# A Mamba block with a mixture of experts on one core: softplus shared between ScalarE and GpSimd, the state copies on ScalarE, and a new table of steps

## Chip, cores and metric

The kernel runs on one NeuronCore of one Trainium2 chip. The metric is the device time of one execution in microseconds (us). The kernel before was timed three times: 2372.17, 2373.80 and 2380.85 us, median 2373.8.

## What is computed

The input is `x`, 4 sequences of 1024 tokens with 256 features. Every token is normalised; the result goes into two branches, and their sum is added to `x`. All of it is float32.

```python
xn = layernorm(x)
out = x + mamba(xn, fwd) + flip(mamba(flip(xn), bwd)) + moe(xn)

def mamba(x, ...):                         # E = 512 channels, N = 16 states each
    xi, z = split(x @ in_w)
    xi    = silu(conv4(xi) + conv_b)       # causal, 4 taps, per channel
    dt, Bm, Cm = split(xi @ xproj_w)
    delta = softplus(dt @ dt_w + dt_b)
    h     = exp(delta * A) * h + (delta * xi) * Bm     # along the 1024 tokens
    y     = sum over states of h * Cm
    return ((y + xi * Dp) * silu(z)) @ out_w

def moe(x, ...):                           # 8 experts, the best 2 per token, capacity 1280
    h = silu(xb @ w1) * (xb @ w2)          # xb: the rows gathered for one expert
    out[tokens] += weight * (h @ w3)
```

Softplus is computed as max(v, 0) + ln(1 + exp(-|v|)).

## The kernel before

**Rounds and units.** After a preamble (layernorm, routing, the first four tiles) the kernel goes through 4 sequences of 4 *units*. A unit is one direction on half a sequence (512 tokens), and it has 4 *rounds*, each of which handles 4 of the 16 states: 64 rounds in all. Beside the scan of its own unit, a round also carries one 128-token tile of the next unit's preparation (`pro`: in-projection, convolution, B, C and delta), one tile of the previous unit's finish (`epi`: the gate with z, the out-projection) and 160 rows of one expert. The first unit has no finish beside it, the last one no preparation; 56 rounds have both.

**Slots.** A round has 16 slots, `s` = 0 to 15, one for each state block n = s // 4 and channel block e = s % 4. In a slot

- ScalarE makes the decay exp(delta * A) into PSUM (L1030, `decay`), at most two ahead of the scans;
- GpSimd makes delta*xi*B for two slots at a time (L718, `product`, eight in a round, two buffers);
- VectorE runs the recurrence over 512 tokens (L1718, *scan s*), and then adds one block of 128 tokens, times C, to y (L1731, *add s*);
- TensorE turns a block of states so that tokens lie on partitions (L1389, *turn s*). Turn s works for add s. It waits for add s-2, since there are two PSUM banks, and every fourth one waits for the scan of its last channel block.

**Tables.** All other steps are hung into the slots by the four tables `PE_AT`, `ACT_AT`, `DVE_AT` and `POOL_AT` (L77 to L82); a negative number is a slot of the round before, one of 16 or more a slot of the round after. GpSimd's numbers count products (0 to 7). Each engine runs its own list in order and waits on semaphores, so a step that is early in one list holds up all that stands behind it.

**The steps that the change touches.** TensorE computes v = dt @ dt_w + dt_b into the PSUM bank `ps_q` (L1217). ScalarE computes |v|, exp(-|v|) and ln(1 + ...) into `sp` (L855, L860, L864). VectorE takes max(v, 0) from `ps_q` and adds `sp` in one instruction (L1618, `delta`), which counts `d_done`. The bank is then free for z of the finishing unit (L1245, `z_in`), which waits for `d_done`. GpSimd multiplies delta and xi (L622, `make_du`, two halves) and copies three small things: the last column of a state block for the next unit (L675, `save`, four in a round; the scan after the next block waits for it) and the halo of three columns of the convolution (L613, `move_halo`). GpSimd also multiplies the expert's gate (L639) and the gate of y with z (L630, `gate_y`; TensorE's L1265 turns its result), and issues the gathering and adding DMAs (L683, L693, L701).

Of the kernel before, what the change touches and what calls it, by code (L numbers as in the profile page):

```python
# [78 lines left out]
ACT_AT = dict(zlast=4, xi=-5, conv=(-3, 0), tanh=1, proj=5, c=6, abs=7, softplus=7, log=8, y=20, z=9, turn=13,
              out=16, slots=5, gate=(9, 10, 13, 15), half=(9, 10, 13, 15), down=22, rows=23, third=9, logset=3)  # L80
DVE_AT = dict(zlast=5, u2=2, delta=7, z=9, up=(8, 12, 14, 16))
POOL_AT = dict(halo=3, du=(5, 7), gated=6, hidden=(5, 7, 8, 9), gather=-6, accum=9, scatter=12)  # L82


def mixed_block(nc, x, ln_g, ln_b, routerT, w12T, w3T, mamba, const, out):

    ctx = ExitStack()
    with ctx:
# [509 lines left out]
        def _(eng):  # L598
# [123 lines left out]
            def iteration(before, now, after):  # L722
                if now and isinstance(now.q, int) and now.q == 0:
                    held(du_done, 2 * now.g + 2 * TT)
                for j in range(2 * NPI):
# [2 lines left out]
                    if j == 0 and before:
                        save(before, NPI - 1)
                    if j in (3, 5, 7) and now:  # L730
                        save(now, (j - 3) // 2)
# [1092 lines left out]
```

## Time and profile before

| | |
|---|---|
| median of three runs | 2373.8 us |
| the profiled execution, as timed | 2376.66 us |
| its span in the trace | 2375.0 us |
| busy: TensorE, VectorE, GpSimd, ScalarE | 2205.7, 2152.5, 2058.7, 1641.5 us |
| one round in the middle (turn 9 at 1032.65 to turn 9 at 1066.79) | 34.14 us |
| granted TensorE clock of the execution | 0.973 (1.00 from 290 to 1100 us) |

Four engines work on one round at the same time and none of them is idle for long, so shares of busy time do not say which one sets the time of a round. That is read from who waits for whom inside a round: the time lines of the engines between two z steps, each with the idle time ahead of an instruction and what ended it.

### The profile page before, as it was taken

Reading aid. Unit: us, or ns where it says so; the run is one execution under the profiler, and the core shown is the slowest. Engines: PE = TensorE matmul, PEld = TensorE weight load, DVE = VectorE, ACT = ScalarE, POOL = GpSimd, SP = SyncE. Lnnn points to the kernel's source line nnn. Section 1 sums busy time; section 2 is a strip of 40 time slices with the busy share of each in tenths; the row PEclk is TensorE's granted clock in tenths of the full one; section 3 lists DMA queues with packets and bytes.
Section 4 is the critical chain, followed back from the end, with each engine's and each line's share of the span. In section 5 each row is a group of like instructions: output and inputs, shape, how many; then the busy total and the mean of one; then the engine's idle time right before and its main releaser. Section 6 shows DMA issues by size and latency. Waiting matters only on the chain.

```text
span 2375.0 us, 59103 instructions
## 1 busy us (share of the span) xinstructions
PE 2205.7 (93%) x16144; PEld 2028.5 (85%) x16144; DVE 2152.5 (91%) x2862; ACT 1641.5 (69%) x3169; POOL 2058.7 (87%) x1672
## 2 busy tenths in 40 slices
PE   6658899999999999999999999999999999999887
PEld 5558889889988998889888988988898898889776
DVE  7329999999999999999998999999999999999996
ACT  6546777777777777777776777777777777777553
POOL 0758899999999999989898998999999999999985
PEclk8659999999999999999999999999999999999999
DMA  5551212323222232223222222222223222211311
GB/s 191 104 192 60 81 46 52 90 54 79 69 65 65 48 96 52 65 72 85 70 48 71 51 79 72 65 77 60 72 54 89 52 78 72 65 42 36 90 40 20
DMA packets 117366, 170.44 MB, mean 72 GB/s; under 512 B 29171, under 2 KB 104819, under 8 KB 108853
## 3 DMA queue, kind: packets, MB, share of 16 engines
q1 hardware_dynamic: 87412, 138.01, 18.0%
q0 software_dynamic: 29696, 29.45, 9.0%
q8 instruction: 108, 1.77, 0.3%
q14 instruction: 150, 1.22, 0.2%
HBM read 137.56 MB, written 34.03 MB: 72 GB/s over the span
## 4 chain that ended last, share of the span: by engine, by line
PE 51%; DVE 16%; issue 15%; POOL 9%; ACT 6%; DMA 1%; DVEq 1%; ACTq 1%; POOLq 0%; SPq 0%
PE ps_m L1303 12%; PE ps_hT L1389 11%; DVE hy L1718 9%; PE ps_m L1316 9%; PE ps_x L1196 6%; POOL bm L718 6%; DVE hy L1731 4%; PE ps_q L1273 4%; PE ps_x L1206 2%; PE ps_q L1232 2%; DVE tg L1645 1%; POOL out L693 1%; PE ps_q L1265 1%; ACT ps_a L1030 1%; ACT th L864 1%
## 5 line engine op out<-in xcount | busy, mean ns | idle before, releaser
L1731 DVE SCALAR_TENSOR_TENSOR hy<-ps_hT,c_t,hy 128x512 f32<-128x512 f32 x1024 | 744.4, 727 | 48.4 <-PE ps_hT L1389 47.2
L718 POOL TENSOR_TENSOR bm<-duT,big 128x1024 f32<-128x1024 f32 x256 | 666.6, 2605 | 8.6 <-DVE hy L1718 5.2
L718 POOL TENSOR_TENSOR bm<-big 128x1024 f32<-128x1024 f32 x256 | 663.9, 2594 | 6.8 <-DVE hy L1718 3.4
L1389 PE MATMUL ps_hT<-cst,hy 128*128 128x128 f32 x4096 | 630.3, 277 | 38.9 <-DVE hy L1718 35.3
L1303 PE MATMUL ps_m<-xbT,wmoe 128*128 128x160 f32 x4096 | 624.9, 301 | 10.3 <-ACT gs L913 6.1
L1718 DVE TENSOR_TENSOR_SCAN hy<-ps_a,state,bm 128x512 f32<-128x512 f32 x480 | 611.3, 1274 | 4.5 <-ACT ps_a L1030 2.5
L1718 DVE TENSOR_TENSOR_SCAN hy<-ps_a,bm 128x512 f32<-128x512 f32 x480 | 581.8, 1213 | 28.2 <-POOL bm L718 18.2
L1303 PEld LDWEIGHTS ps_m<-xbT,wmoe 128*128 128x128 f32 x4096 | 573.6, 191 | 17.5 <-issue 13.0
L1389 PEld LDWEIGHTS ps_hT<-cst,hy 128*128 128x128 f32 x4096 | 479.8, 142 | 115.2 <-issue 78.2
L1030 ACT ACTIVATE ps_a<-big,negA 128x512 f32<-128x512 f32 x480 | 327.6, 691 | 94.8 <-DVE hy L1718 92.5
L1030 ACT ACTIVATE ps_a<-dT,negA 128x512 f32<-128x512 f32 x480 | 327.1, 691 | 63.3 <-DVE hy L1718 57.1
L1316 PE MATMUL ps_m<-hm,wmoe 128*128 128x160 f32 x2048 | 300.3, 299 | 1.9 <-POOL hm L639 1.9
L639 POOL TENSOR_TENSOR hm<-tg,gs 128x320 f32<-128x320 f32 x256 | 285.5, 1115 | 16.0 <-DVE tg L1645 8.3
L1316 PEld LDWEIGHTS ps_m<-hm,wmoe 128*128 128x128 f32 x2048 | 282.1, 190 | 2.7 <-POOL hm L639 2.6
L693 POOL DMA_INDIRECT out<-ybr,to_row x128 | 190.6, 1489 | 75.6 <-issue 68.2
L1196 PE MATMUL ps_x<-xi,taps 128*128 128x128 f32 x1536 | 200.9, 283 | 12.5 <-ACT ps_x L824 12.5
L1196 PEld LDWEIGHTS ps_x<-xi,taps 128*128 128x128 f32 x1536 | 191.0, 199 | 13.8 <-ACT ps_x L824 10.5
L907 ACT ACTIVATE tg<-ps_m 128x320 f32<-128x320 f32 x256 | 113.1, 442 | 104.3 <-PE ps_m L1303 103.0
L675 POOL COPY state<-hy 128x4 f32<-128x4 f32 (+1 forms) x256 | 108.6, 424 | 76.5 <-DVE hy L1718 76.5
L683 POOL DMA_INDIRECT xbr<-xf_d,from_row x128 | 123.1, 962 | 49.5 <-issue 37.1
L832 ACT ACTIVATE th<-ps_x 128x512 f32<-128x512 f32 x64 | 38.2, 597 | 183.1 <-PE ps_x L1196 183.1
L1245 PE MATMUL ps_q<-in_w,xnE 128*128 128x512 f32 x240 | 117.0, 610 | 28.7 <-issue 28.7
(158 smaller groups left out, 2962.2 us busy)
## 6 DMA issues: line engine op xcount, KB each, us to landing
big<-bT_d SPq DMA_DIRECT2D x64, 1024.0 KB, 5.0
wmoe<-in_w12T SPq DMA_DIRECT2D x64, 256.0 KB, 3.5
wmoe<-in_w3T SPq DMA_DIRECT2D x64, 128.0 KB, 3.4
xnP<-xnT_d SPq DMA_DIRECT2D x64, 128.0 KB, 4.5
xnE<-xnT_d SPq DMA_DIRECT2D x60, 128.0 KB, 2.1
out<-ygT POOLq DMA_DIRECT2D x60, 128.0 KB, 3.2
taps<-taps_d SPq DMA_DIRECT2D x8, 768.0 KB, 4.4
big<-in_x SPq DMA_DIRECT2D x8, 512.0 KB, 5.5
```

Source lines behind the costliest of these rows:

```text
L639: eng.tensor_tensor(hm[:, 2 * i:2 * i + 2, :].rearrange("p f c -> p (f c)"), tu[i % 2][:], gs[i % 2][:], ALU.mult).then_inc(hm_done, 1)
L683: eng.indirect_dma_start(xbr[:, j, :], None, xf_d, bass.IndirectOffsetOnAxis(ap=from_row[:, j, 0:1], axis=0)).then_inc(xb_in, 16)
L693: eng.indirect_dma_start(out, bass.IndirectOffsetOnAxis(ap=to_row[:, j, 0:1], axis=0), ybr[:, j * D:(j + 1) * D], None, bounds_check=TOKEN ...
L718: eng.tensor_tensor(bm[j % 2][:], duT[it.uu % 2][:, 2 * half:2 * half + 2, :], bbc[:, bass.ds(it.q % 2, 1), n, :].broadcast_to([P, 2, H]), ...
L1030: eng.activation((ps_x if third else ps_a[s % 2])[:, :], dT[it.uu % 2][:, e, :], ACT.Exp, scale=negA[DIR[it.uu]][:, bass.ds(it.q * NPI + n ...
L1196: ins = eng.matmul(ps_x[:, e * P:(e + 1) * P], taps[:, e * HALO + k, :], xi[:, e, off:off + P], start=False, stop=(k == HALO - 1), skip_gr ...
L1245: ins = eng.matmul(ps_q[:, :], xnE[:, k, :], in_w[d][:, k, E:2 * E], start=(k == 0), stop=(k == KD - 1))
L1303: ins = eng.matmul(ps_m[up][:, f * CH:(f + 1) * CH], w12[w][:, k, c0:c0 + P], xbT[:, k, :], start=(k == 0), stop=(k == KD - 1))
L1316: ins = eng.matmul(ps_m[0][:, k * CH:(k + 1) * CH], w3[w][:, f, k * P:(k + 1) * P], hm[:, f, :], start=(f == 0), stop=(f == FB - 1))
L1389: ins = eng.transpose(ps_hT[tt % 2][:, e * P:(e + 1) * P], h[n % 2][:, e, tt * P:(tt + 1) * P], ident)
L1718: eng.tensor_tensor_scan(h[n % 2][:, e, flip], ex_of(s)[:, flip], bm[s // 2 % 2][:, e % 2, flip], init, ALU.mult, ALU.add)\
L1731: eng.scalar_tensor_tensor(out=y[par][:, tt, :], in0=ps_hT[tt % 2][:, :], scalar=c_t[par][:, tt, bass.ds(it.q * NPI + n, 1)], in1=y[par][: ...
```

## The change

Softplus's last step is split. ScalarE writes max(v, 0) from `ps_q` straight into the delta tile (`relu_v`, counting the new semaphore `v_max`), and GpSimd adds `sp` to it in place (`add_delta`, counting `d_done`). VectorE's `delta` remains only for the four tiles of the preamble. `z_in` now waits for `v_max` in place of `d_done`. `save` and `move_halo` become ScalarE instructions, and `tanh_conv` gets a wait for `d_done` of the round before, because `sp` lies in the same tile as its output. The tables of steps are new.

```diff
-PE_AT = dict(zlast=3, xi=-6, conv=(-1, 0), proj=3, v=6, c=5, y=17, z=8, turn=13, out=(15, 15), slots=1,
-             gate=(7, 9, 12, 14), up=(7, 11, 14, 15), down=(18, 18, 20, 20), rows=22)
...
+PE_AT = dict(zlast=3, xi=-7, conv=(-1, 0), proj=3, v=6, c=4, y=17, z=9, turn=13, out=(15, 15), slots=1,
+             gate=(8, 10, 12, 15), up=(7, 11, 14, 15), down=(19, 19, 20, 20), rows=22)
+ACT_AT = dict(halo=5, save=(6, 12, 15, 17), zlast=4, xi=-4, conv=(-4, -2), tanh=2, proj=5, c=6, abs=7, relu=9,
+              softplus=8, log=8, y=19, z=10, turn=13, out=16, slots=2, gate=(10, 11, 14, 17),
+              half=(10, 11, 13, 16), down=22, rows=23, third=8, logset=4)
+DVE_AT = dict(zlast=5, u2=2, z=10, up=(9, 11, 13, 16))
+POOL_AT = dict(delta=6, halo=8, du=(7, 7), gated=6, hidden=(6, 8, 9, 9), gather=-6, accum=9, scatter=12)
...
+            def add_delta(uu, q, ps):
+
+                held(sp_step, ps * 3 + 3)
+                held(v_max, ps - (TT - 1))
+                part = bass.ds(pro_tt(uu, q) * P, P)
+                eng.tensor_tensor(dT[uu % 2][:, :, part], dT[uu % 2][:, :, part], sp[:], ALU.add).then_inc(d_done, 1)
...
+                held(d_done, ps)
                 eng.activation(th[:], cv, ACT.Tanh, scale=0.5).then_inc(th_done, 1)
...
+            def relu_v(uu, q, ps):
+
+                held(v_mm, ps + 1)
+                part = bass.ds(pro_tt(uu, q) * P, P)
+                eng.activation(dT[uu % 2][:, :, part], ps_q[:, :].rearrange("p (e t) -> p e t", e=ET), ACT.Relu)\
+                   .then_inc(v_max, 1)
...
+                eng.activation(state[:, bass.ds(it.q * NPI + n, 1), :].rearrange("p a e -> p (a e)"),
+                               h[n % 2][:, :, col:col + 1].rearrange("p e a -> p (e a)"), ACT.Copy).then_inc(saved, 1)
...
+                eng.activation(dst, src, ACT.Copy).then_inc(halo, 1)
...
-                    eng.wait_ge(d_done, es + (2 * TT + 1))
+                    eng.wait_ge(v_max, es + (TT + 1))
```

Three places in the lists show what moved. The first is ScalarE between |v| (L855 before, L848 after) and the first tanh of the expert's gate (L907). L1030 and L1044 are the decays, L860 the exponential, L864 the logarithm, L854 the new maximum. Before:

```order
L855 ACTIVATE th<-ps_q 128x512
L860 ACTIVATE th<-th 128x512
L1030 ACTIVATE ps_a<-big,negA 128x512
L864 ACTIVATE th<-th 128x512
L1030 ACTIVATE ps_x<-big,negA 128x512
L907 ACT_TABLE_LOAD
L907 ACTIVATE tg<-ps_m 128x320
```

After:

```order
L848 ACTIVATE th<-ps_q 128x512
L1044 ACTIVATE ps_x<-big,negA 128x512
L860 ACTIVATE th<-th 128x512
L864 ACTIVATE th<-th 128x512
L1044 ACTIVATE ps_a<-big,negA 128x512
L854 ACTIVATE dT<-ps_q 128x4x128
L1044 ACTIVATE ps_a<-big,negA 128x512
L907 ACT_TABLE_LOAD
L907 ACTIVATE tg<-ps_m 128x320
```

A decay now stands between |v| and the exponential, and the maximum stands behind the logarithm and one more decay; the table load and the first gate come one decay later.

The second place is TensorE from v (L1217 before, L1241 after) to the second half of the gates. L1389 and L1413 are turns, L1303 and L1327 the expert's gate and up products (four instructions each), L1245 and L1269 z, L1177 and L1201 the in-projection xi. Before:

```order
L1217 MATMUL ps_q<-dtb,dt_w 128x128 x4
L1389 MATMUL ps_hT<-cst,hy 128x128 x4
L1303 MATMUL ps_m<-xbT,wmoe 128x160 x8
L1389 MATMUL ps_hT<-cst,hy 128x128 x4
L1245 MATMUL ps_q<-in_w,xnE 128x512 x2
L1389 MATMUL ps_hT<-cst,hy 128x128 x4
L1303 MATMUL ps_m<-xbT,wmoe 128x160 x4
L1389 MATMUL ps_hT<-cst,hy 128x128 x4
L1177 MATMUL ps_x<-xnP,in_w 128x128 x8
```

After:

```order
L1241 MATMUL ps_q<-dtb,dt_w 128x128 x4
L1413 MATMUL ps_hT<-cst,hy 128x128 x4
L1327 MATMUL ps_m<-xbT,wmoe 128x160 x4
L1413 MATMUL ps_hT<-cst,hy 128x128 x4
L1327 MATMUL ps_m<-xbT,wmoe 128x160 x4
L1413 MATMUL ps_hT<-cst,hy 128x128 x4
L1269 MATMUL ps_q<-in_w,xnE 128x512 x2
L1201 MATMUL ps_x<-xnP,in_w 128x128 x8
L1413 MATMUL ps_hT<-cst,hy 128x128 x4
```

z goes one turn later, and xi follows it with no turn between the two; of the two expert products ahead of z one now stands behind a turn.

The third place is GpSimd in the last part of a round. L718 and L713 are products, L639 and L641 the expert's gate, L622 and L624 the halves of du, L630 and L632 the gate of y, L675 the save, L615 the new addition. Before:

```order
L718 TENSOR_TENSOR bm<-big 128x1024
L675 COPY state<-hy 128x4
L639 TENSOR_TENSOR hm<-tg,gs 128x320
L622 TENSOR_TENSOR duT<-dT,u 128x2x128
L718 TENSOR_TENSOR bm<-big 128x1024
L630 TENSOR_TENSOR sz<-hy,sz 128x512
L718 TENSOR_TENSOR bm<-big 128x1024
L675 COPY state<-hy 128x4
L639 TENSOR_TENSOR hm<-tg,gs 128x320
L622 TENSOR_TENSOR duT<-dT,u 128x2x128
L718 TENSOR_TENSOR bm<-big 128x1024
```

After:

```order
L713 TENSOR_TENSOR bm<-big 128x1024 x2
L641 TENSOR_TENSOR hm<-tg,gs 128x320
L615 TENSOR_TENSOR dT<-dT,th 128x4x128
L632 TENSOR_TENSOR sz<-hy,sz 128x512
L713 TENSOR_TENSOR bm<-big 128x1024
L624 TENSOR_TENSOR duT<-dT,u 128x2x128 x2
L713 TENSOR_TENSOR bm<-big 128x1024
```

The addition stands ahead of the gate of y, and both halves of du have gone behind the last product.

## Rows read from the trace of the kernel before

**Rows 1.** The profile's page: busy us by engine (share of the span) and instructions.
```profile
PE 2205.7 (93%) x16144; PEld 2028.5 (85%) x16144; DVE 2152.5 (91%) x2862; ACT 1641.5 (69%) x3169; POOL 2058.7 (87%) x1672
```

**Rows 2.** Time line, TensorE, one round: start, duration, instruction, [idle before it].
```profile
1032.65 0.60 PE L1389 MATMUL ps_hT<-cst,hy 128*128 128x128 f32 x4
1033.09 1.25 PE L1303 MATMUL ps_m<-xbT,wmoe 128*128 128x160 f32 x8
...
1034.61 1.95 PE L1177 MATMUL ps_x<-xnP,in_w 128*128 128x128 f32 x16
...
1038.33 0.65 PE L1389 MATMUL ps_hT<-cst,hy 128*128 128x128 f32 x4 [0.24 <-DVE hy L1718]
...
1043.88 1.89 PE L1273 MATMUL ps_q<-out_w,ygT 128*128 128x256 f32 x8
...
1048.03 0.60 PE L1389 MATMUL ps_hT<-cst,hy 128*128 128x128 f32 x4
...
1061.08 0.66 PE L1389 MATMUL ps_hT<-cst,hy 128*128 128x128 f32 x4
...
1063.75 0.60 PE L1389 MATMUL ps_hT<-cst,hy 128*128 128x128 f32 x4
1065.00 1.95 PE L1245 MATMUL ps_q<-in_w,xnE 128*128 128x512 f32 x4 [0.64 <-issue]
1066.79 0.60 PE L1389 MATMUL ps_hT<-cst,hy 128*128 128x128 f32 x4
```

**Rows 3.** Time line, VectorE, the same round.
```profile
1048.89 0.75 DVE L1731 SCALAR_TENSOR_TENSOR hy<-ps_hT,c_t,hy 128x512 f32<-128x512 f32 x1 [0.79 <-PE ps_hT L1389]
...
1064.20 0.69 DVE L1618 SCALAR_TENSOR_TENSOR big<-ps_q,th 128x512 f32 x1 [0.89 <-ACT th L864]
1064.81 1.21 DVE L1718 TENSOR_TENSOR_SCAN hy<-ps_a,bm 128x512 f32<-128x512 f32 x1
1065.94 0.72 DVE L1731 SCALAR_TENSOR_TENSOR hy<-ps_hT,c_t,hy 128x512 f32<-128x512 f32 x1
1066.58 0.48 DVE L1645 SCALAR_TENSOR_TENSOR tg<-tg,ps_m 128x320 f32<-128x320 f32 x1
1066.98 1.22 DVE L1718 TENSOR_TENSOR_SCAN hy<-ps_x,bm 128x512 f32<-128x512 f32 x1
...
1069.79 1.22 DVE L1718 TENSOR_TENSOR_SCAN hy<-ps_a,bm 128x512 f32<-128x512 f32 x1 [0.36 <-POOL bm L718]
```

**Rows 4.** Time line, ScalarE, the softplus of the same round.
```profile
1061.36 0.60 ACT L855 ACTIVATE th<-ps_q 128x512 f32<-128x512 f32 x1
1062.07 0.63 ACT L860 ACTIVATE th<-th 128x512 f32<-128x512 f32 x1
1062.61 0.67 ACT L1030 ACTIVATE ps_a<-dT,negA 128x512 f32<-128x512 f32 x1
1063.22 0.61 ACT L864 ACTIVATE th<-th 128x512 f32<-128x512 f32 x1
1063.74 0.67 ACT L1030 ACTIVATE ps_x<-dT,negA 128x512 f32<-128x512 f32 x1
```

**Rows 5.** Time lines, TensorE and VectorE: a turn in mid-round, and its add.
```profile
990.21 0.60 PE L1389 MATMUL ps_hT<-cst,hy 128*128 128x128 f32 x4
...
990.84 0.75 DVE L1731 SCALAR_TENSOR_TENSOR hy<-ps_hT,c_t,hy 128x512 f32<-128x512 f32 x1 [0.28 <-PE ps_hT L1389]
```

**Rows 6.** Time line, GpSimd: the gate of y, and copies.
```profile
1003.33 1.75 POOL L630 TENSOR_TENSOR sz<-hy,sz 128x512 f32<-128x512 f32 x1
1004.55 2.84 POOL L718 TENSOR_TENSOR bm<-duT,big 128x1024 f32<-128x1024 f32 x1
...
1025.01 0.19 POOL L613 COPY xi<-xi 128x12 f32<-128x12 f32 x1
```

**Rows 7.** Time line, VectorE, first unit: two delta steps, a round apart.
```profile
247.59 0.69 DVE L1618 SCALAR_TENSOR_TENSOR big<-ps_q,th 128x512 f32<-128x512 f32 x1 [0.79 <-ACT th L864]
...
280.50 0.69 DVE L1618 SCALAR_TENSOR_TENSOR big<-ps_q,th 128x512 f32<-128x512 f32 x1 [0.80 <-ACT th L864]
```

More of the change, by code:

```diff
@@ L70 @@
 Iteration = namedtuple("Iteration", "b uu q g epi pro")
-PE_AT = dict(zlast=3, xi=-6, conv=(-1, 0), proj=3, v=6, c=5, y=17, z=8, turn=13, out=(15, 15), slots=1,
-             gate=(7, 9, 12, 14), up=(7, 11, 14, 15), down=(18, 18, 20, 20), rows=22)
[L79 to L82, printed above, removed]
+PE_AT = dict(zlast=3, xi=-7, conv=(-1, 0), proj=3, v=6, c=4, y=17, z=9, turn=13, out=(15, 15), slots=1,
[5 more added lines that the diff above has]
+POOL_AT = dict(delta=6, halo=8, du=(7, 7), gated=6, hidden=(6, 8, 9, 9), gather=-6, accum=9, scatter=12)
 def mixed_block(nc, x, ln_g, ln_b, routerT, w12T, w3T, mamba, const, out):
@@ L251, in mixed_block @@
         proj_sb, bT_out, v_mm, sp_step = sem("proj_sb"), sem("bT_out"), sem("v_mm"), sem("sp_step")
+        v_max = sem("v_max")
         d_done, du_done, yi_mm, yi_done = sem("d_done"), sem("du_done"), sem("yi_mm"), sem("yi_done")
@@ L727, in iteration @@
                         product(now, j)
[L728 to L731, printed above, removed]
                     near = [2 * j, before, now, after]
@@ L753, in iteration @@
                             zero_halo(DIR[(it.uu + 2) % UNITS])
+                    it = due(2 * POOL_AT["delta"], *near)
+                    if it and it.pro:
+                        add_delta((it.uu + 1) % UNITS, it.q, it.g + TT)
                     for i, step in enumerate(POOL_AT["du"]):
@@ L1039, in iteration @@
                     near = [s, before, now, after]
+                    for n, step in enumerate(ACT_AT["save"]):
+                        it = due(step, *near)
+                        if it:
+                            save(it, n)
                     it = due(ACT_AT["slots"], *near)
@@ L1059, in iteration @@
                         y_init((it.uu + 1) % UNITS, it.q, it.g + TT, it.g - TT if it.epi else None)
+                    it = due(ACT_AT["halo"], *near)
+                    if it and it.pro:
+                        move_halo(DIR[(it.uu + 1) % UNITS], it.g + TT)
                     it = due(ACT_AT["xi"], *near)
@@ L1081, in iteration @@
                         softplus_abs(it.g + TT)
+                    it = due(ACT_AT["relu"], *near)
+                    if it and it.pro:
+                        relu_v((it.uu + 1) % UNITS, it.q, it.g + TT)
                     it = due(ACT_AT["softplus"], *near)
@@ L1253, in z_last @@
                     eng.wait_ge(yi_done, ITERS)
-                    eng.wait_ge(d_done, ITERS)
+                    eng.wait_ge(v_max, ITERS - TT)
                 eng.wait_ge(o_sb, q + (ITERS - 2 * TT))
@@ L1759, in iteration @@
                             times_up(it.g, i)
-                    it = due(DVE_AT["delta"], *near)
-                    if it and it.pro:
-                        delta((it.uu + 1) % UNITS, it.q, it.g + TT)
             run(eng, iteration)
```

19 lines of the change are left out of this document (7 added, 12 removed).

## The prediction

> **What bounds the kernel now.** I read busy times first. Three engines are near full: TensorE 93% of the span, VectorE 91%, GpSimd 87%; ScalarE, at 69%, is not [rows 1]. Such shares don't tell which engine sets a round, so I took the time lines of one round, looking for idle time and what ended it. The round from turn 9 at 1032.65 to the next turn 9 at 1066.79 is 34.14 us [rows 2]. I count from turn 0 at 1048.03 and write +13.05 for 13.05 us later.
>
> TensorE has two gaps. At +15.72 it begins turn 8 (1063.75), a turn takes 0.44 (1032.65 to 1033.09), so z could begin at +16.16; it begins at +16.97 (1065.00): 0.81 lost. Turn 12 (1038.33) shows 0.24 idle, ended by a scan. Without the two a round is 33.1 us, TensorE's own work. The reader is to see what ends the larger gap: z waits for delta (1064.20, 0.69 long), and delta itself had made VectorE wait 0.89 for ScalarE's logarithm [rows 3, 4]. So one chain, v - |v| - exp - log - delta - z, ends last there. VectorE then waits for TensorE at slot 0 (0.79), and once for GpSimd's product (0.36) [rows 3]. The round is a ring through three engines rather than one engine's work.
>
> **The change part by part.**
>
> *VectorE.* A round loses delta: 0.61 from its start to the next scan (1064.20 to 1064.81) and the 0.89 ahead of it, 1.5 us [rows 3]. That is worth 1.5 only where VectorE is the end of the ring.
>
> *z.* TensorE's list up to v's end holds the same instructions, so v ends at +13.05 again (1061.08, the turn behind v) [rows 2]. |v| starts 0.28 behind that. By the spacings of [rows 4]: from an activation to an independent one 0.54, from a decay on 0.61, from an activation to one that needs its result 0.71, from the logarithm to a decay 0.52. Before, the chain was |v|, exp, decay, log, delta. Now it is |v|, decay, exp, log, decay, maximum: 0.28 + 0.54 + 0.61 + 0.71 + 0.52 + 0.61 = 3.27, so the maximum starts at +16.32. It has the shape of |v|, 0.60 long, and with the 0.11 that lay between delta's end (1064.89) and z it lets z go at +17.03, against +16.97 before. The release is not earlier. But TensorE comes later. Ahead of z now stand turn 7, an up product, turn 8, a gate product and turn 9. A product is 1.08 (1033.09 to 1034.61, less the turn between), so that is 3 x 0.44 + 2 x 1.08 = 3.48: TensorE is there at +16.53, and 0.3 later if turn 8 has to wait for scan 7. The wait falls from 0.81 to 0.5 or less. With 0.54 behind the two decays also, z would go 0.14 sooner; I keep that as an end.
>
> *Behind z.* xi now follows z directly. z takes 1.79 (1065.00 to 1066.79), xi has the same busy time [rows 2]: turn 10 begins at 17.03 + 3.58 = +20.61. VectorE needs it for add 10. From a turn's start to its add it is 0.63 in mid-round [rows 5] and 0.86 at slot 0 (1048.03 to 1048.89) [rows 2, 3]. I take 0.63, being the mid-round row, and keep 0.86. From there VectorE runs without a gap: add to next 0.64, scan to add 1.13, an up product 0.40, z's silu (delta's form) 0.60 [rows 3]. To add 13 that is (0.64 + 0.60 + 1.13) + (0.64 + 0.40 + 1.13) + (0.64 + 1.13) = 6.31, so add 13 begins at +27.55 to +27.78. Turn 15 waits for its end, 0.72, and some 0.06: +28.33 to +28.56. TensorE alone would be there at 20.61 + 4 x (0.44 + 1.08) + 0.88 for turn 13 and the turning of the gated y, four instructions like a turn = +27.6. **So the wait that z loses comes back in front of turns 12, 14 and 15**, 0.7 to 0.95 us. Slot 15 was 4.15 behind its turn (1043.88 to 1048.03) and gets the last gate product: 0.44 + 4.15 + 1.08 = 5.67. Next turn 0: +34.00 to +34.23, or +33.86 with z at its early end. Against 34.14 that is -0.28 to +0.09; over the 56 rounds with both sides -16 to +5 us. I take 34.05, a little above the mid-round row, for the rounds whose turns answer later: -5 us.
>
> *The first unit* has no z and no ring through TensorE: 32.91 a round [rows 7]. Here delta's 0.61 and the wait of 0.79 go, less some 0.1 to 0.4 in which the first up step waits for the later gate: 1.0 to 1.4 in each of 4 rounds, -5 us.
>
> *ScalarE* gets 4 saves, the halo copy and the maximum: the nearest rows are 0.60 for the maximum and, for the copies, GpSimd's own 0.19 [rows 4, 6], together 1.55 a round. It is idle for 31% of the span [rows 1], 10 us of a round, and the saves wait for scans that the decay in front of them has already passed; I put this at nothing beyond what the chain above holds. Uncovered it would be 56 x 1.55 = 87 us. Gains I exclude: ScalarE gives nothing up. As to table loads, the list of the changed kernel has two in a round, as before.
>
> *GpSimd* loses 4 saves and a halo copy, 0.19 each, 0.95 in all, and gets the addition. Its nearest row is the gate of y, two tiles of the same size: the next product starts 1.22 later, and it lasts 1.75 [rows 6]. So a round of it grows by 0.3 to 0.8. Of 13% idle [rows 1], 4.4 us a round, a part is the issue of DMAs, which isn't counted as busy. I take 0.3 and put it at nothing; if no time of GpSimd's were free it would be 56 x 0.3 to 0.8, 17 to 45 us. Behind the addition stand the gate of y, on which TensorE's turn in slot 13 waits, product 7 and both halves of du. The gathering and adding DMAs keep their slots.
>
> Against VectorE's 0.69 for the whole of delta [rows 3], the 1.22 to 1.75 here and the maximum's 0.60 on ScalarE are together two and a half times the work. The Trainium skill speaks against both moves. "GPSIMD Engine Reference", section "Engine selection", gives elementwise additions to VectorE, as GpSimd is about twice as slow with two inputs; the rows agree. By this rule alone each round loses 0.5 to 1.1 us, and the sum would be an estimated loss of 30 to 60 us. "ScalarE: Activation LUTs", section "Rules for kernel authors", would leave the maximum on VectorE too; the rows don't bear that out, 0.60 being under 0.69.
>
> *The rest.* The other moved steps (the tanh and the expert's rows on ScalarE, down and c on TensorE) stay ahead of v, whose +13.05 I therefore keep; each 0.1 that they put it off would cost 56 x 0.1 us. SP's list of loads and stores is as it was; its load for the next z waits for a z that is 0.06 later, its load for xi for one that is earlier, and either is needed a round later. The tanh's new wait is for GpSimd's addition 12 slots earlier. The preamble keeps delta on VectorE. The last unit's 4 rounds have neither delta nor z's chain.
>
> **Sum.** The profiled execution took 2376.66 us, 2.9 over the median of the three runs. 2376.7 - 5 - 5 = 2366.7 by its own time, 2364 by the median; by the ends (-22 to +1) 2352 to 2375.
>
> **The rivals.**
>
> *TensorE alone sets the round.* For it: VectorE is 1.5 us a round lighter, and TensorE has the largest busy time [rows 1]. Against it: the 6.31 us from add 10 to add 13 hold no delta, so they get no shorter. The round would be 33.1: 56 x 1.04 + 5 = 63 us less, 2311; with half of the waits gone, 2340.
>
> *GpSimd becomes the end of the ring (the other side).* Place: product 5, which scan 10 needs, and the gate of y. For it: VectorE already waits 0.36 for a product at scan 10 [rows 3], so nothing is free there, and a GpSimd round that grows reaches the next product 5 later by as much. It decides from the point at which the addition costs more than the copies gave back plus what is free elsewhere in the round; from about 1.8 us on, if the 13% hold half a microsecond that is free. Then each round grows by some 0.5: 56 x 0.5 - 5 = +23, 2397. Against it: the gate of y, same size and operands, costs 1.22. The Trainium skill's rule above is on this rival's side.
>
> *Nothing is gained.* Every 0.1 us that ScalarE is later with the maximum puts z, xi and add 10 off by 0.1. With 0.2, because of saves ahead of it, a round is 34.25 and the time 2375.
>
> **How the numbers follow.** My forecast, 2352 to 2375 around 2364, has 0.45; TensorE alone or part of the way there 0.23; GpSimd 0.17; nothing gained 0.15, a third of it slower still. A measurement of this kernel tells about 0.5%, 12 us, so faster means under 2362. Of the forecast's 0.45 some 0.19 lie under it, with 0.23 from the first rival: 0.42. Slower: 0.17 + 0.05 = 0.22. The rest, 0.36, is within. The range takes in half of the first rival and half of the second: 2325 to 2397, about 0.2 being left out. The forecast's own range is 2352 to 2375.
>
> **What would show it.** Right: z (L1269) released by ScalarE's maximum, some 17.0 us behind turn 0; add 10 idle behind TensorE; turns 12, 14 and 15 idle behind VectorE, 0.7 to 0.95 us together; rounds of 34.0 to 34.2; first-unit rounds under 32. Wrong: turns 14 and 15 with no idle time, and rounds near 33.1 (first rival), or VectorE idle behind GpSimd's products and the turn of the gated y late (second rival). The addition's time to the next instruction, 1.22 or over 1.9, tells the second.

## The result and the profile after

The changed kernel takes 2395.5 us (median of 4 runs, 2393.0 to 2396.7), against 2376.2 for the kernel before on the same chip: ratio 1.0080, 95% interval 1.0065 to 1.0095. That is 0.8% slower; forecast were 2364 us, slightly faster, with 2397 as the range's upper end. The profiled execution has a span of 2392.1 us, 17.1 more than before.

The page's first part, as in [rows 1]:

```profile
PE 2236.9 (94%) x16144; PEld 2029.3 (85%) x16144; DVE 2130.3 (89%) x2802; ACT 1687.0 (71%) x3545; POOL 2087.5 (87%) x1416
```

VectorE is 22 us lighter, ScalarE 45 and GpSimd 29 us heavier. Where the 17.1 us are, by the starts of scan 0 of each round in both time lines: the first scan +1.7 (in the profiles of all kernels here it starts between 161.3 and 164.7, in no order), round 0 +1.3, the first unit's other three rounds -3.1 in all (32.90 to 31.88 each), the 55 rounds from 4 to 58 +11.4, the last five rounds +4.6, behind the last scan +1.2. In the middle (rounds 8 to 55, 24 of either kind) the median round of an even unit goes from 34.05 to 34.19, of an odd unit (whose scans start from the saved column) from 34.30 to 34.62. The even rounds of the changed kernel lie in two groups, around 34.05 and 34.25; with rounds 4 to 58 their median is 34.24.

The losses at the two ends go with TensorE's granted clock, which has two levels here, 2.4 and 1.2 GHz. In round 0 it is at the lower one from 168.5 to 185.5, 17.0 us in one stretch; before it was there for 10.3 us in two stretches, from 170.1 on. It falls while TensorE stands idle for 4.63 us, until gathered rows have landed (171.1); before, this wait was 2.73. In the last unit the clock falls twice for 3.4 us (at 2254.0 and 2267.7), before once (2306.8). In the middle rounds either kernel has one such stretch, so what follows isn't the clock's.

One even round of TensorE's time line, as in [rows 2]; turn 0 is at 1019.13:

```profile
1019.13 0.60 PE L1413 MATMUL ps_hT<-cst,hy 128*128 128x128 f32 x4
...
1032.22 0.66 PE L1413 MATMUL ps_hT<-cst,hy 128*128 128x128 f32 x4
...
1034.26 0.65 PE L1413 MATMUL ps_hT<-cst,hy 128*128 128x128 f32 x4 [0.30 <-DVE hy L1742]
...
1036.27 1.88 PE L1269 MATMUL ps_q<-in_w,xnE 128*128 128x512 f32 x4
1037.99 1.95 PE L1201 MATMUL ps_x<-xnP,in_w 128*128 128x128 f32 x16
1039.78 0.60 PE L1413 MATMUL ps_hT<-cst,hy 128*128 128x128 f32 x4
...
1047.65 0.66 PE L1413 MATMUL ps_hT<-cst,hy 128*128 128x128 f32 x4
...
1053.38 0.60 PE L1413 MATMUL ps_hT<-cst,hy 128*128 128x128 f32 x4
```

Turn 8 (1034.26) waits 0.30 for scan 7; z (1036.27) has no idle time ahead of it any more; turn 10 is at +20.65, turn 15 at +28.52, the next turn 0 at +34.25. VectorE in the same round, as in [rows 3]:

```profile
1020.00 0.75 DVE L1755 SCALAR_TENSOR_TENSOR hy<-ps_hT,c_t,hy 128x512 f32<-128x512 f32 x1 [1.35 <-PE ps_hT L1413]
...
1030.48 0.75 DVE L1755 SCALAR_TENSOR_TENSOR hy<-ps_hT,c_t,hy 128x512 f32<-128x512 f32 x1 [0.51 <-PE ps_hT L1413]
...
1038.59 0.49 DVE L1669 SCALAR_TENSOR_TENSOR tg<-tg,ps_m 128x320 f32<-128x320 f32 x1 [0.27 <-ACT tg L907]
1039.27 1.22 DVE L1742 TENSOR_TENSOR_SCAN hy<-ps_a,bm 128x512 f32<-128x512 f32 x1 [0.20 <-POOL bm L713]
1040.52 0.75 DVE L1755 SCALAR_TENSOR_TENSOR hy<-ps_hT,c_t,hy 128x512 f32<-128x512 f32 x1
...
1046.86 0.73 DVE L1755 SCALAR_TENSOR_TENSOR hy<-ps_hT,c_t,hy 128x512 f32<-128x512 f32 x1
```

Most of the 1.5 us that delta and its wait took is now idle time in other places: 1.35 at add 0 (0.79 before), 0.51 at add 5 (0.17 before), 0.27 for the first gate's tanh, 0.20 for a product. ScalarE, as in [rows 4], from |v| to that tanh (the longest row without a tile name is the load of a function table):

```profile
1032.50 0.60 ACT L848 ACTIVATE th<-ps_q 128x512 f32<-128x512 f32 x1
...
1035.49 0.58 ACT L854 ACTIVATE big<-ps_q 128x512 f32 x1
1036.11 0.69 ACT L1044 ACTIVATE ps_a<-dT,negA 128x512 f32<-128x512 f32 x1
1036.82 1.28 ACT L907 ACT_TABLE_LOAD   x1
1038.12 0.44 ACT L907 ACTIVATE tg<-ps_m 128x320 f32<-128x320 f32 x1
```

From |v| to the tanh it is 5.62. Before, |v| stood at 1061.36 [rows 4] and the tanh 4.36 behind it:

```profile
1065.72 0.44 ACT L907 ACTIVATE tg<-ps_m 128x320 f32<-128x320 f32 x1
```

The addition on GpSimd, whose next instruction, the gate of y, starts 1.23 later, as the nearest row said [rows 6]:

```profile
1041.86 1.75 POOL L615 TENSOR_TENSOR big<-big,th 128x512 f32 x1
1043.09 1.75 POOL L632 TENSOR_TENSOR sz<-hy,sz 128x512 f32<-128x512 f32 x1
```

### The profile page after: what moved, and what is told of

Its sections match the earlier page's. It is cut to its first block, busy times and chain, and to the rows that moved or that the text cites. A ratio compares the mean times of both kernels' runs of the same rounds, so it can differ in the third digit from the quotient of the medians.

```text
span 2392.1 us, 59385 instructions
## 1 busy us (share of the span) xinstructions
PE 2236.9 (94%) x16144; PEld 2029.3 (85%) x16144; DVE 2130.3 (89%) x2802; ACT 1687.0 (71%) x3545; POOL 2087.5 (87%) x1416
## 3 DMA queue, kind: packets, MB, share of 16 engines
q14 instruction: 150, 1.23, 0.2%
## 4 chain that ended last, share of the span: by engine, by line
PE 60%; DVE 19%; issue 11%; POOL 4%; ACT 3%; DMA 1%; DVEq 1%; ACTq 0%; POOLq 0%; SPq 0%
PE ps_hT L1413 14%; DVE hy L1742 11%; PE ps_m L1340 10%; PE ps_m L1327 9%; PE ps_x L1220 7%; DVE hy L1755 5%; PE ps_q L1297 4%; PE ps_q L1269 4%; PE ps_x L1201 4%; PE ps_x L1230 2%; POOL bm L713 2%; PE ps_q L1256 2%; DVE sz L1649 2%; POOL out L688 1%; DVE tg L1669 1%
## 5 line engine op out<-in xcount | busy, mean ns | idle before, releaser
L713 POOL TENSOR_TENSOR bm<-big 128x1024 f32<-128x1024 f32 x256 | 644.2, 2584 | 44.3 <-DVE hy L1742 39.1
L1413 PE MATMUL ps_hT<-cst,hy 128*128 128x128 f32 x4096 | 623.8, 280 | 58.8 <-DVE hy L1742 33.1
L713 POOL TENSOR_TENSOR bm<-duT,big 128x1024 f32<-128x1024 f32 x256 | 651.1, 2609 | 28.5 <-DVE hy L1742 23.6
L1327 PE MATMUL ps_m<-xbT,wmoe 128*128 128x160 f32 x4096 | 633.2, 300 | 4.7 <-ACT ybr L927 2.9
L1413 PEld LDWEIGHTS ps_hT<-cst,hy 128*128 128x128 f32 x4096 | 462.6, 142 | 149.8 <-issue 63.2
L1327 PEld LDWEIGHTS ps_m<-xbT,wmoe 128*128 128x128 f32 x4096 | 576.3, 191 | 10.2 <-issue 7.1
L1044 ACT ACTIVATE ps_a<-big,negA 128x512 f32<-128x512 f32 x480 | 332.6, 694 | 68.7 <-DVE hy L1742 66.0
L1044 ACT ACTIVATE ps_a<-dT,negA 128x512 f32<-128x512 f32 x480 | 332.8, 694 | 43.0 <-DVE hy L1742 37.7
L641 POOL TENSOR_TENSOR hm<-tg,gs 128x320 f32<-128x320 f32 x256 | 296.8, 1207 | 3.3 <-DVE tg L1669 2.2
L907 ACT ACTIVATE tg<-ps_m 128x320 f32<-128x320 f32 x256 | 111.0, 434 | 103.9 <-PE ps_m L1327 103.2
L913 ACT ACTIVATE gs<-ps_m 128x320 f32<-128x320 f32 x256 | 111.1, 434 | 103.6 <-POOL hm L641 87.3
L899 ACT ACTIVATE xbT<-ps_m,affine 128x160 f32<-128x160 f32 x128 | 55.0, 480 | 141.1 <-PE ps_m L1309 141.1
L1201 PEld LDWEIGHTS ps_x<-xnP,in_w 128*128 128x128 f32 x960 | 117.9, 194 | 31.6 <-issue 26.1
```

The source lines that it names most:

```text
L641: eng.tensor_tensor(hm[:, 2 * i:2 * i + 2, :].rearrange("p f c -> p (f c)"), tu[i % 2][:], gs[i % 2][:], ALU.mult).then_inc(hm_done, 1)
L713: eng.tensor_tensor(bm[j % 2][:], duT[it.uu % 2][:, 2 * half:2 * half + 2, :], bbc[:, bass.ds(it.q % 2, 1), n, :].broadcast_to([P, 2, H]), ...
L1044: eng.activation((ps_x if third else ps_a[s % 2])[:, :], dT[it.uu % 2][:, e, :], ACT.Exp, scale=negA[DIR[it.uu]][:, bass.ds(it.q * NPI + n ...
L1201: ins = eng.matmul(ps_x[:, e * P:(e + 1) * P], in_w[d][:, k, e * P:(e + 1) * P], xnP[:, k, :], start=(e == 0 and k == 0), stop=(k == KD - ...
L1327: ins = eng.matmul(ps_m[up][:, f * CH:(f + 1) * CH], w12[w][:, k, c0:c0 + P], xbT[:, k, :], start=(k == 0), stop=(k == KD - 1))
L1413: ins = eng.transpose(ps_hT[tt % 2][:, e * P:(e + 1) * P], h[n % 2][:, e, tt * P:(tt + 1) * P], ident)
```

## The experiments

Each ratio is to the kernel before, run beside it; in brackets the 95% interval. The expectations set explanations against each other under letters. A: the new order of steps costs the time, not the moves. B and later G: GpSimd's addition. C and later F: ScalarE, in F its maximum ahead of the first gate's tanh. D: neither ScalarE nor GpSimd has room where the halves of delta land. E: the copies. H: VectorE's lighter round is worth nothing, the order of TensorE's steps and ScalarE's chain set the round.

**Moves without the new steps.** All three moves of the change, the shared instructions at their old steps (but for the first half of du on GpSimd, which goes behind the addition, from product 5 to 7):

```
-... z=9, ... gate=(8, 10, 12, 15) ...      (TensorE, and so on for the other tables)
+... z=8, ... gate=(7, 9, 12, 14) ...
+ACT_AT = dict(halo=5, save=(6, 12, 15, 17), ..., abs=7, relu=8, softplus=7, log=8, ...
+DVE_AT = dict(zlast=5, u2=2, z=9, up=(8, 12, 14, 16))
```

> The three moves between engines are kept (maximum and copies on ScalarE, addition on GpSimd), but every instruction that both kernels have goes back to its old step; the maximum stands one slot behind |v|, the addition in slot 12. Theory A (the order of TensorE's products against the turns sets the round; the new steps cost the time, not the moves): z finds the maximum done when TensorE arrives at +16.2, the 0.81 wait of before is gone and nothing new waits for it; a middle round 33.3 to 33.7, the whole 2330 to 2350 us. Theory B (GpSimd's addition costs it, through the product that scan 10 needs): the addition is the same here, so no better than the changed kernel, 2390 to 2400. Theory C (ScalarE, with 1.5 us more a round): likewise 2385 or more.

2397.2 us, 1.0088 (1.0074 to 1.0102): theory A falls. Its mechanism was there: z begins without idle time. But VectorE stops elsewhere. ScalarE, then VectorE's first up step, in this run:

```profile
1038.83 0.60 ACT L849 ACTIVATE th<-ps_q 128x512 f32<-128x512 f32 x1
...
1040.69 0.57 ACT L855 ACTIVATE big<-ps_q 128x512 f32 x1
...
1042.39 1.28 ACT L908 ACT_TABLE_LOAD   x1
1043.68 0.44 ACT L908 ACTIVATE tg<-ps_m 128x320 f32<-128x320 f32 x1
```

```profile
1044.15 0.49 DVE L1670 SCALAR_TENSOR_TENSOR tg<-tg,ps_m 128x320 f32<-128x320 f32 x1 [1.25 <-ACT tg L908]
```

The maximum stands in a chain on ScalarE without idle time: |v|, exp, logarithm, table load, tanh of the first gate, which starts 4.85 behind |v| (4.36 before). VectorE, relieved of delta, arrives earlier at the step that needs that tanh, and waits 1.25. TensorE then waits too, for the gate's next activation, which stands behind that tanh:

```profile
1044.59 1.33 PE L1328 MATMUL ps_m<-xbT,wmoe 128*128 128x160 f32 x8 [0.61 <-ACT gs L914]
```

From 300 to 2180 the first of these waits comes to 66.9 us in all, the second to 33.4, 54 times each.

**One part of the moves at a time, old steps.** The copies alone; the split alone; and all moves, but with the maximum on VectorE (slot 6, behind |v|):

```
+                eng.tensor_scalar(dT[uu % 2][:, :, bass.ds(tt * P, P)],
+                                  ps_q[:, :].rearrange("p (e t) -> p e t", e=ET), 0.0, None, ALU.max).then_inc(v_max, 1)
```

> The kernel before, and of the change only the copies: the states' last columns and the halo are copied by ScalarE, delta stays whole on VectorE, every shared instruction at its old step. After the first runs theory A (the new steps cost the time) has fallen and theory D stands in its place: the two halves of delta land where ScalarE (from |v| to the first gate's tanh) and GpSimd (the whole round) have no room, the copies cost nothing. D: 2370 to 2377 us, rounds of 34.0 and 34.3 as before. Rival E (the copies on ScalarE cost their time, 4 x 0.2 + 0.2 a round): 2395 to 2430.

> The other part alone: delta is split (maximum on ScalarE, addition on GpSimd), the copies stay on GpSimd, shared instructions at their old steps. By D GpSimd then carries the addition (1.23) with nothing given back (0.95): its round is full, products 10 to 15 come late, and rounds grow to 34.4 to 34.8; 2405 to 2430 us, more than with all moves. Rival F (only ScalarE's maximum ahead of the first gate's tanh costs): as with all moves and old steps, 2392 to 2399.

> The run with all moves at their old steps, except that VectorE takes the maximum (slot 6, behind |v|); GpSimd still adds, ScalarE still copies. By D at the old steps it is ScalarE's maximum, ahead of the logarithm and the first gate's tanh, that makes VectorE's first up step wait 1.25 us; here that wait falls to under 0.5 and nothing else is late: 2368 to 2382 us. Rival G (GpSimd's addition is what costs, at these steps too): 2390 or more, as with ScalarE's maximum.

The copies alone: 2378.0, 0.9997 (0.9983 to 1.0012): they cost nothing, E falls. The split alone: 2392.0, 1.0056 (1.0038 to 1.0074): it costs 13 us, and not the 25 to 50 that a full GpSimd would have made; rival F had it, just. With the copies beside it, in the first run, it cost 21; the two intervals just touch, and why the two together would be dearer by 8 no run shows.

All moves with the maximum on VectorE: 2386.8, 1.0037 (1.0024 to 1.0051), between the two expectations. It gives back 10 to 12 of the 21 us. The tanh starts 4.36 behind |v| again and VectorE's wait for it is gone. In its place VectorE's maximum waits for |v| in its own slot, 37 us in 55 waits from 300 to 2180, and turn 8 waits for the scan behind it:

```profile
1029.76 0.69 DVE L1642 TENSOR_SCALAR big<-ps_q 128x512 f32 x1 [1.14 <-ACT th L848]
```

So about half of the loss comes back when ScalarE is rid of the maximum. That this new wait is the other half, the trace suggests; no run removes it.

**Changes to the new steps.** Gate products a slot earlier, the same with the maximum right behind |v|, and VectorE's third up step later:

```
-gate=(8, 10, 12, 15)
+gate=(7, 10, 12, 14)           (first run; the second also z=8, relu=7)
-DVE_AT = ... up=(9, 11, 13, 16)
+DVE_AT = ... up=(9, 11, 14, 16)   (third run alone)
```

> The changed kernel with TensorE's first gate product one slot earlier (ahead of turn 8) and its last one ahead of turn 15, as before the change. Theory A: turns 8 and 15 come later by 1.08 by themselves and no longer wait (0.2 to 0.3 each); z still has to wait for the maximum at +17.0, so turn 10 stays where it is; a middle round loses 0.2 to 0.3, 2379 to 2385 us. Theory B (GpSimd): TensorE's order changes nothing, 2393 to 2397. If z alone set the round: also nothing, 2393 to 2397.

> As the run with the gate products earlier, and besides ScalarE takes the maximum right behind |v| (ahead of exp and logarithm) and z stands one slot earlier. Theory A: z is released at +14.6 and begins when TensorE arrives behind turn 8 and two products, at about +16.2; turn 10 at +20.2 instead of +20.7, and with the last gate product ahead of turn 15 a middle round of 33.4 to 33.9; 2335 to 2360 us. Theory B (GpSimd): scan 10 still waits for its product and the round stays at 34.3 or more, 2380 to 2397. Theory C (ScalarE): the logarithm and so the addition come 0.6 later than now; if that matters, over 2395.

> The changed kernel with VectorE's third up step in slot 14 again instead of 13. Theory A: in middle rounds nothing waits for it (turn 15 needs only addition 13, which stands ahead of it), so nothing changes there; in the last unit's four rounds VectorE's wait of up to 1.41 for the gate's tanh goes: 3 to 5 us less, about 2391. If the 13 us that VectorE waits in all for that tanh were on the path: 13 less, 2382.

The first two: 2466.6, 1.0382 (1.0368 to 1.0396), and 2462.6, 1.0364 (1.0350 to 1.0378), far off for both theories. I had put the last gate product ahead of the third up product without its partner's step: it needs the tile that the third tanh frees, and all behind it waits. TensorE, then VectorE, in the first of the two:

```profile
1038.31 2.44 PE L1327 MATMUL ps_m<-xbT,wmoe 128*128 128x160 f32 x16 [1.01 <-ACT tg L907]
```

```profile
1040.87 0.49 DVE L1669 SCALAR_TENSOR_TENSOR tg<-tg,ps_m 128x320 f32<-128x320 f32 x1 [2.50 <-PE ps_m L1327]
```

In the second, turn 10 did come earlier, at +20.14 in even and +20.26 in odd units (medians; 20.64 and 20.78 in the changed kernel), and the wait behind it ate that. The third, 2392.5, 1.0073 (1.0059 to 1.0087): not to be told from the changed kernel by its time. VectorE's longest wait for a gate's tanh in the changed kernel stands in the last unit:

```profile
2249.49 1.28 DVE L1742 TENSOR_TENSOR_SCAN hy<-ps_a,state,bm 128x512 f32<-128x512 f32 x1 [0.89 <-POOL bm L713]
...
2259.32 0.49 DVE L1669 SCALAR_TENSOR_TENSOR tg<-tg,ps_m 128x320 f32<-128x320 f32 x1 [1.41 <-ACT tg L907]
```

In the third run the longest is 0.6, and rounds 60 to 62 take 103.5 us instead of 104.9 (101.5 before): this step is a part of the last unit's loss. How big a part stays open, since TensorE's clock falls only once in this run's last unit (at 2300.3) and not twice. The waits for that tanh in the middle rounds stayed (the whole list has 11.3 us instead of 13.1); they are the first up step's.

**Other steps.** I then worked out a table of steps by walking through the engines' lists with the durations of rows; the core of it, against the steps of before:

```
-PE_AT: z=8, out=(15, 15), slots=1, gate=(7, 9, 12, 14), up=(7, 11, 14, 15), down=(18, 18, 20, 20)
+PE_AT: z=9, out=(14, 15), slots=3, gate=(7, 10, 11, 12), up=(7, 11, 13, 15), down=(17, 19, 19, 20)
-ACT_AT: log=8, conv=(-3, 0), gate=(9, 10, 13, 15), half=(9, 10, 13, 15), third=9
+ACT_AT: log=7, conv=(-2, -1), gate=(9, 10, 12, 17), half=(9, 10, 12, 15), third=8
-POOL_AT: du=(5, 7), gated=6
+POOL_AT: du=(6, 6), gated=5
```

> The copies alone on ScalarE, delta whole on VectorE, and a table of steps that I worked out by walking through the lists of instructions with the durations of the rows (gate products one slot further ahead of their users, the conv's activations later, du and the gate of y a slot earlier on GpSimd). D: GpSimd has 0.95 a round to spare and can use it, rounds of 32.5 to 33.2 near TensorE's own work; 2310 to 2345 us. If the order of the steps hardly matters (the ring has its 34 from the three engines' work alone): 2365 or more.

> All the moves of the change with a table of steps worked out in the same way. D: GpSimd's round is 8 products and the addition, the gate of y, du, four hidden products and its DMAs' issue, some 33.5 us by the rows, and no order of steps gets under that: rounds of 33.5 to 34.0; 2350 to 2378 us, 25 to 50 us above the kernel with the copies alone. Rival F (ScalarE): it can't be worked around, 2385 or more. If the split costs nothing in itself: the same as the copies alone with their steps.

The copies with this table: 2307.7, 0.9705 (0.9685 to 0.9724), the fastest kernel here, 3% under the one before and 3.7% under the changed one, with delta whole on VectorE. Its page:

```profile
PE 2188.7 (95%) x16144; PEld 2015.6 (87%) x16144; DVE 2149.7 (93%) x2862; ACT 1695.9 (74%) x3485; POOL 2018.9 (88%) x1356
```

and VectorE's wait for turns in the list of waits (us in total, times, longest), first of the changed kernel, then of this one:

```profile
DVE hy L1755 <- PE ps_hT L1413: 100.6, 129, 2.0
```

```profile
DVE hy L1730 <- PE ps_hT L1388: 7.8, 21, 2.5
```

Rounds are 32.84 (even) and 33.13 (odd): what the prediction called TensorE's own work, 33.1. With the copies on ScalarE at the old steps it was 2378: the order is worth 70 us to it. All moves with a table of their own: 2363.4, 0.9938 (0.9919 to 0.9957), better than before, within what was expected, but not for D's reason, as the next runs show.

**The added work by itself.** To the fastest kernel one instruction is added a round whose result is overwritten: the change's maximum on ScalarE, ahead of the logarithm, or an addition of the change's size on GpSimd:

```
+                eng.activation(dT[uu % 2][:, :, part], ps_q[:, :].rearrange("p (e t) -> p e t", e=ET), ACT.Relu)
```

```
+                eng.tensor_tensor(duT[uu % 2][:, :, part], dT[uu % 2][:, :, part], dT[uu % 2][:, :, part], ALU.add)
```

> The copies alone with the searched table (2308 us), and one more activation a round: ScalarE also takes the maximum of v into delta's place, ahead of the logarithm; VectorE's whole delta overwrites it, so it is only added work. F (ScalarE's chain from |v| over the logarithm to the first gate's tanh is full): logarithm, delta, z and the tanh come 0.5 to 0.6 later, 0.3 to 0.5 us a round, 2322 to 2338 us. If ScalarE's idle 26% take it up: 2304 to 2311.

> The copies alone with the searched table (2308 us), and one more addition a round: in slot 10 GpSimd adds delta to itself into du's place, of the size of the change's addition; du overwrites it, so it is only added work. G (GpSimd's round is full, about 32.2 of its 33 us by the rows): the round grows by what doesn't fit, 0.5 to 0.9 us, VectorE's scans wait for products; 2335 to 2360 us, about where all moves with searched steps came out (2363). If GpSimd's idle 12% take it up: 2304 to 2312.

With the maximum: 2324.2, 0.9781 (0.9760 to 0.9803); it costs 16 to 18 us, as F says. With the addition: 2313.5, 0.9731 (0.9714 to 0.9748), some 6; G falls, GpSimd takes 1.23 us more a round almost for nothing. (Here only du waits for the addition; in the change delta itself does.) VectorE's delta in the kernel without and with the maximum:

```profile
1002.76 0.69 DVE L1617 SCALAR_TENSOR_TENSOR big<-ps_q,th 128x512 f32 x1 [0.26 <-issue]
```

```profile
1014.55 0.69 DVE L1624 SCALAR_TENSOR_TENSOR big<-ps_q,th 128x512 f32 x1 [0.53 <-ACT th L848]
```

Not all of the maximum's price is paid in this chain. Between the two profiled executions lie 22.6 us. The 55 middle rounds have 14.2 of them, 0.26 each, and the last three rounds of the first unit 5.4. There TensorE's clock stays at 2.4 GHz without the maximum; with it, it falls to 1.2 GHz for 3.4 us in every one of the three, after a wait of 1.60 us at turn 10. Such waits were there without the maximum too (1.38, 1.64 and 1.38), and the clock didn't fall. TensorE from 199 to 297, first without the maximum, then with it (busy us of each engine, then the mean granted clock, DMA share, GB/s):

```profile
199.00:297.00 98.00, 90.87 (x712) 85.52 (x712) 95.47 (x117) 73.87 (x152) 85.73 (x57) 1.00 0.24 69
```

```profile
199.00:297.00 98.00, 90.52 (x671) 85.40 (x669) 90.81 (x110) 71.25 (x147) 81.82 (x54) 0.95 0.22 63
```

**Is VectorE's lighter round worth anything?** All moves of the change in the fastest kernel's table (maximum in slot 7, addition in slot 10); and the same with a table worked out anew:

> All moves of the change (delta split, copies on ScalarE) in the searched table of the copies alone (2308 us); the maximum ahead of the logarithm in slot 7, the addition in slot 10. H (VectorE's lighter round is worth nothing, since TensorE's order of turns and ScalarE's chain set the round; only ScalarE's maximum is paid): as with the maximum beside, 2318 to 2330 us. If VectorE were the end of the ring there: 0.5 us a round less than with the maximum beside, under 2300.

> All moves of the change, with a table of steps worked out anew from the copies' one, now with GpSimd's durations of the last runs (a hidden product 0.82, not 1.0; its DMAs 1.4 and 1.1 to issue). H: TensorE's own work of some 33 us is the floor with and without the split, and steps can be found that hide ScalarE's maximum too: 2298 to 2318 us, equal to the copies alone. If the split costs in itself: 2330 or more.

In the fastest kernel's table: 2331.2, 0.9811 (0.9797 to 0.9824). With delta gone from VectorE it is not faster than with the maximum as mere added work (2324), but 7 us slower. The prices of the two pieces of added work, 0.0076 and 0.0026 of the kernel before's time, add up to 0.0102, and all moves cost 0.0106: what VectorE gave up brought nothing here that these intervals show. ScalarE and VectorE in this run:

```profile
1012.93 0.60 ACT L845 ACTIVATE th<-ps_q 128x512 f32<-128x512 f32 x1
1013.42 0.59 ACT L851 ACTIVATE big<-ps_q 128x512 f32 x1
...
1015.18 0.68 ACT L1041 ACTIVATE ps_x<-dT,negA 128x512 f32<-128x512 f32 x1
```

```profile
1016.14 1.22 DVE L1739 TENSOR_TENSOR_SCAN hy<-ps_x,bm 128x512 f32<-128x512 f32 x1 [1.00 <-PE ps_hT L1410]
```

Where delta was (0.26 of waiting and 0.61 of work), scan 8 now stands idle for 1.00: it reads the decay that ScalarE starts at 1015.18, behind the softplus (the row names a turn; the one that scan 8 needs, turn 7, had begun at 1012.66).

With a table worked out anew: 2337.1, 0.9834 (0.9820 to 0.9847), a miss; in the trace scan 8 and a later one wait 0.3 to 0.4 each for ScalarE's decays, which my walk had on time, and an up step 0.4 for TensorE. Whether some order hides the maximum is open; the best kernel with the split is 23 us above the best without.

**The new steps by themselves,** with delta whole (slot 7, as before) and the copies on ScalarE; **and nothing moved,** in the fastest kernel's table:

> The new steps of the change with delta left whole on VectorE (slot 7 as before), copies on ScalarE. H: the new steps put z and xi right behind each other and the last two gate products behind turns that wait; without the split they are worse than the old ones by 0.6 to 1 us a round, 2410 to 2440 us, so that the changed kernel is a split that gives back most of what its steps cost. If the steps are neutral and the split costs: as before, 2370 to 2380.

> Nothing moved between engines (delta on VectorE, copies on GpSimd), only the searched table of steps. H: GpSimd's round has room for its copies (it took 1.23 more for 6 us in all): 2305 to 2318 us, so that the whole gain against before is the order's. If the copies' 0.95 a round on GpSimd is on the path: 2330 to 2360.

The new steps: 2430.1, 1.0228 (1.0214 to 1.0242). With delta in slot 7 they lose 54 us by themselves (no other slot was tried for it), and the split gives 35 of them back. In the middle rounds that is 0.61 a round, just what delta takes from its start to the next scan. So in these steps VectorE's slots are on the ring, and taking delta off them is worth all of its length; without the split TensorE waits 61.5 us for scans from 300 to 2180, in the kernel before 19.9.

Nothing moved: 2345.7, 0.9873 (0.9858 to 0.9888), a miss. In this order moving the copies is worth some 40 us, and it isn't their 0.19. GpSimd, then VectorE:

```profile
1028.51 2.35 POOL L716 TENSOR_TENSOR bm<-duT,big 128x1024 f32<-128x1024 f32 x1
1031.15 0.19 POOL L673 COPY state<-hy 128x4 f32 x1 [0.28 <-DVE hy L1716]
1032.31 1.00 POOL L699 DMA_DIRECT2D out<-ygT  x1 [0.97 <-issue]
1032.97 1.25 POOL L637 TENSOR_TENSOR hm<-tg,gs 128x320 f32<-128x320 f32 x1
1033.80 2.74 POOL L716 TENSOR_TENSOR bm<-duT,big 128x1024 f32<-128x1024 f32 x1
```

```profile
1036.57 1.22 DVE L1716 TENSOR_TENSOR_SCAN hy<-ps_a,bm 128x512 f32<-128x512 f32 x1 [1.13 <-POOL bm L716]
```

The save waits in GpSimd's list for the last scan of the round before; a DMA and a hidden product stand behind it, and only then product 1, for which scan 2 waits 1.13. From 300 to 2180 VectorE waits 51.8 us for products in this run, and 3.3 with the copies on ScalarE. The saves' places among GpSimd's products are those of the kernel before; others were not tried.

**The odd units.** The changed kernel, all scans from zero (the carried state is left out):

```
-                init = state[:, bass.ds(it.q * NPI + n, 1), e] if it.uu % 2 == 1 else 0.0
+                init = 0.0
```

> The changed kernel, but the scans of the second and fourth units of a batch start from zero instead of the saved column (the carried state is left out). Scans are then 0.06 shorter in these units. If VectorE's slots are part of the ring there, as I left out in the forecast, these rounds fall from 34.6 to 34.2 as in the other units, 28 x 0.4 = 11 us: 2382 to 2387. If not, 2393 to 2397.

2386.4, 1.0035 (1.0021 to 1.0048): 9 to 11 us under the changed kernel, as expected if these slots are on the ring. Odd rounds are 34.25, even ones 34.22, as good as they were (rounds 8 to 55).

## Why the prediction was wrong

*The walk through an even round held.* Maximum at +16.36 (16.32 forecast), turn 10 at +20.65 (20.61), add 10 at +21.39 (21.24 to 21.47), add 13 at +27.73 (27.55 to 27.78), turn 15 at +28.52 (28.33 to 28.56), slot 15 5.73 long (5.67), next turn 0 at +34.25 (34.00 to 34.23, so 0.02 past its upper end). One thing in it was off: z waits for nothing, since TensorE itself comes 0.3 later than the 16.53 + 0.3 given.

*The step that failed is the sum made of it: "I take 34.05, a little above the mid-round row, for the rounds whose turns answer later: -5 us".* Three things were wrong with it. The turn's answer was taken at 0.63; it is 0.74 here, halfway to the other end, 0.86. 34.14, against which it was set, is one round; the median of even rounds before is 34.05, so that the 34.05 taken from the walk meant no gain. And odd units were not walked: each VectorE slot is longer there by 0.06, the new ring has more of VectorE's slots in it (scans 5 to 7 ahead of turn 8, adds 10 to 13 ahead of turn 15), and these rounds lost 0.32 where even ones lost 0.14. The run without the carried state shows that nearly the whole difference between odd and even rounds in the changed kernel, 0.43, goes with it; before, the difference was 0.25. So 28 x 0.18 = 5 us are this (4 by the means of rounds 4 to 59, where even ones lost 0.15 and odd ones 0.28). Together the middle rounds brought +11.4 where -5 stood.

*Costs put at nothing.* The last unit (+4.6 with round 63) had up steps and gate activations in another order; the run with the third up step later gives back 1.4 of it. Round 0 and what lies ahead of it and behind the last scan are 4 us, of which the start of the first scan differs as much between runs of nearly one order. TensorE's clock had no term in the sum: round 0's +1.3 goes with 17.0 us at 1.2 GHz instead of 10.3, and four runs with these steps but for one (gate products, maximum, third up step, initial state) have 17.1 us there too, and their round 0 takes 37.3 to 39.6 us, against 35.9 before.

*The first unit* was right in three of its four rounds, -1.0 each (1.0 to 1.4 forecast). With round 0 it gave -1.8 where -5 stood.

*"ScalarE ... at nothing beyond what the chain above holds"* was wrong in its reason. The chain was followed to the maximum, for z, and no further; behind it stand the table load and the tanh for which VectorE's first up step waits. At the old steps that is more than z's lost wait gives: the kernel loses 21 us, and half of them come back when the maximum goes to VectorE. The new steps move that tanh's users away, and cost 54 us themselves with delta whole. ScalarE's 31% of idle time hid about half of the maximum (60 x 0.58 = 35 us, of which 16 to 18 were paid as added work); none of that idle time lies between |v| and the tanh.

*The rivals.* "TensorE alone sets the round" was near the right floor, 33.1, but with another order, not with this one: turns 8, 12, 14 and 15 wait 0.2 to 0.3 each. "GpSimd becomes the end" did not come: the addition took 1.23, and as added work it costs 6 us. But GpSimd isn't free of blame: from 300 to 2180 VectorE waits for products 30 times, 13.1 us in all. Before it did so 3 times, 1.0 us; the 0.36 that the prediction read was one of these three, and not the rule. "Nothing is gained", with its slower third, is nearest to what came.

*The addition and the maximum by themselves.* To the next instruction the addition takes 1.23 on GpSimd, against 0.61 for the whole of delta on VectorE. The Trainium skill, "GPSIMD Engine Reference", "Engine selection", has additions about twice as slow on GpSimd, and the trace agrees; the price of it, as added work, was 6 us and not the 30 to 60 that the prediction worked out by that rule. The maximum is shorter on ScalarE (0.58) than on VectorE (0.69 by itself, in the run that has it there), and yet the kernel with all moves at old steps is 10 to 12 us faster with it on VectorE, by the place and not by the duration. The Trainium skill, "ScalarE: Activation LUTs", "Rules for kernel authors", which keeps a maximum on VectorE, I had set aside for the shorter row; at those steps the run is on the page's side.

## What to carry to other kernels

Where three in-order engines hand each other work in a ring, the load taken off one of them may be worth nothing: delta on VectorE was worth all of its 0.61 a round in the changed kernel's steps, and nothing in the fastest kernel's. Ask which instruction comes next there, and follow the engine that takes the work to the next thing that somebody waits for, past the one you had in mind. Walk each kind of round, compare with its median and not with one instance. And try the order before the engines: the steps alone gave 31 us here, the copies, worth nothing in the old order, 40 more in the new one, and the split cost in both other orders in which it was set against a whole delta, 13 to 21 us and 23. And look at TensorE's clock before putting a difference down to a chain: at both ends of the kernel parts of the differences went with it here.

## What was not expected of the hardware

A scan of 128x512 whose first value comes from a tile takes 0.06 us longer than one that starts at a constant, in the changed kernel's page (line, tiles, count, then busy us and mean ns):

```profile
L1742 DVE TENSOR_TENSOR_SCAN hy<-ps_a,state,bm 128x512 f32<-128x512 f32 x480 | 612.9, 1277 | 5.2 <-POOL bm L713 2.4
L1742 DVE TENSOR_TENSOR_SCAN hy<-ps_a,bm 128x512 f32<-128x512 f32 x480 | 584.1, 1217 | 26.9 <-POOL bm L713 26.7
```

And copies of 0.19 us in GpSimd's list cost some 40 us in all, 0.7 a round, in one order, by what one of them waits for, and nothing in another.
